# Normalisers kept on all 128 partitions instead of one row and a broadcast

### What is the reference?

```python
kv = x @ Wkv_a
c_kv, k_rope = kv[..., :512], rope(kv[..., 512:])
c_kv = c_kv * rsqrt(mean(c_kv * c_kv, -1, keepdims=True) + RMS_EPS) * kv_norm_w
k_nope, v = split(c_kv @ Wkv_b)                 # 16 heads, 128 + 128
scores = einsum('bqhd,bkhd->bhqk', q, k) / sqrt(192)     # causal mask
attn = softmax(scores)
out = einsum('bhqk,bkhd->bqhd', attn, v) @ Wo
x = layernorm(x + out)
x = layernorm(x + ffn(x))       # gated ffn, int8 weights, inner width 8192
```

### Which lines change?

In three stages the normaliser is computed on all 128 partitions from the sum in PSUM, and the float32 broadcast matmuls, with the copies of their results, are gone. PSUM banks of the broadcasts are dropped, and waits for the new buffers are added.

```diff
# latent projection
-    rstdB = ... ("rstdB", [1, 512], F32)
+    rstdB = ... ("rstdB", [128, 512], F32)
...
                     tok_ln = P.op("ACT", lambda e: e.activation(
-                        rstdB[:, :], pss[0:1, :], AF.Ln,
-                        bias=consts_sb[0:1, 0:1], scale=1.0 / 512.0),
-                        waits=[("pe", mm_tok["ss"]), t_c])
+                        rstdB[:, :], pss[:, :], AF.Ln,
+                        bias=consts_sb[:, 0:1], scale=1.0 / 512.0),
+                        waits=[("pe", mm_tok["ss"]), t_c] + rstd_free)
...
-                    tok_bc = P.op("PE", lambda e, rp=tt % 2: e.matmul(
-                        prr[rp][:, :], ones1f[:, :], rstdB[:, :], start=True, stop=True),
-                        waits=[("act", tok_ex)] + prr_free[tt % 2], inc="pe")
...
-                            kvnw_sb[:, oc:oc + 1], prr[rp][:, :],
+                            kvnw_sb[:, oc:oc + 1], rstdB[:, :],
                             ALU.mult, ALU.mult),
-                            waits=[("pe", tok_bc), t_kvnw] if oc == 0 else [],
+                            waits=[("act", tok_ex), t_kvnw] if oc == 0 else [],
                             inc="dve")
-                    prr_free[tt % 2] = [("dve", P.cnt["dve"])]
+                    ss_free = ss_free + [("dve", P.cnt["dve"])]
+                    rstd_free = [("dve", P.cnt["dve"])]
# attention
                         tok_dc = P.op("DVE", lambda e: e.tensor_copy(
-                            den_row[:, :], pden[0:1, :]), waits=[("pe", P.cnt["pe"])], inc="dve")
+                            dfull[:, :], pden[:, :]), waits=[("pe", P.cnt["pe"])], inc="dve")
                         pden_free = [("dve", tok_dc)]
                         tok_r = P.op("DVE", lambda e: e.reciprocal(
-                            rden[:, :], den_row[:, :]), inc="dve")
-                        tok_bc = P.op("PE", lambda e: e.matmul(
-                            pmisc[:, :], ones1f[:, :], rden[:, :], start=True, stop=True),
-                            waits=[("dve", tok_r)] + pmisc_free + pkn_free[0], inc="pe")
-                        pmisc_free = []
-                        pkn_free[0] = []
-                        tok_rr = P.op("DVE", lambda e: e.tensor_copy(
-                            rrep[:, :], pmisc[:, :]), waits=[("pe", tok_bc)], inc="dve")
-                        pmisc_free = [("dve", tok_rr)]
+                            rrep[:, :], dfull[:, :]), inc="dve")
# output projection and first layernorm
                 P.op("ACT", lambda e: e.activation(
-                    mrow[:, :], pmD[0:1, :], AF.Copy, scale=1.0 / 2048.0),
-                    waits=[("pe", tok_stats)])
+                    mrep[:, :], pmD[:, :], AF.Copy, scale=1.0 / 2048.0),
+                    waits=[("pe", tok_stats)] + bc_free)
+                bc_free = []
                 P.op("ACT", lambda e: e.activation(
-                    vrow[:, :], pvD[0:1, :], AF.Copy, scale=1.0 / 2048.0))
+                    rrepD[:, :], pvD[:, :], AF.Copy, scale=1.0 / 2048.0))
...
-                tok_bc1 = P.op("PE", lambda e: e.matmul(
-                    pb1[:, :], ones1f[:, :], mrow[:, :], start=True, stop=True),
-                    waits=[("act", tok_rstd)] + bc_free, inc="pe")
-                bc_free = []
-                tok_bc2 = P.op("PE", lambda e: e.matmul(
-                    pb2[:, :], ones1f[:, :], rstdD[:, :], start=True, stop=True), inc="pe")
-                tok_cm = P.op("DVE", lambda e: e.tensor_copy(mrep[:, :], pb1[:, :]),
-                              waits=[("pe", tok_bc2)])
-                tok_cr = P.op("DVE", lambda e: e.tensor_copy(rrepD[:, :], pb2[:, :]), inc="dve")
-                bc_free = [("dve", tok_cr)]
+                tok_cr = P.op("ACT", lambda e: e.activation(
+                    rrepD[:, :], rrepD[:, :], AF.Exp, scale=-0.5), inc="act")
+                bc_free = [("act", tok_cr)]
```

More of the change, by code:

```diff
@@ L445, in build_nc @@
                 sqRB = b.enter_context(nc.sbuf_tensor("sqRB", [64, 512], BF16))
-                rstdB = b.enter_context(nc.sbuf_tensor("rstdB", [1, 512], F32))
+                rstdB = b.enter_context(nc.sbuf_tensor("rstdB", [128, 512], F32))
                 rmB1 = b.enter_context(nc.sbuf_tensor("rmB1", [32, 512], F32))
@@ L452, in build_nc @@
                 pkr = b.enter_context(nc.psum_tensor("pkrB", [128, 512], F32))
-                prr = [b.enter_context(nc.psum_tensor(f"prrB{i}", [128, 512], F32)) for i in range(2)]
                 t_wk_ld = [P.dma("PL", wkva_sb[:, 576 * c:576 * (c + 1)], t_wkva[c])
@@ L461, in build_nc @@
                 ss_free = []
+                rstd_free = []
                 kr_free = []
-                prr_free = {0: [], 1: []}
                 raw_free = {0: [], 1: []}
@@ L551, in build_nc @@
                     ss_free = [("act", tok_ex)]
-                    tok_bc = P.op("PE", lambda e, rp=tt % 2: e.matmul(
-                        prr[rp][:, :], ones1f[:, :], rstdB[:, :], start=True, stop=True),
-                        waits=[("act", tok_ex)] + prr_free[tt % 2], inc="pe")
-                    prr_free[tt % 2] = []
                     for oc in range(4):
@@ L597, in build_nc @@
                 den_row = cph.enter_context(nc.sbuf_tensor("den_row", [1, 512], F32))
-                rden = cph.enter_context(nc.sbuf_tensor("rden", [1, 512], F32))
+                dfull = cph.enter_context(nc.sbuf_tensor("dfull", [128, 512], F32))
                 rrep = cph.enter_context(nc.sbuf_tensor("rrep", [128, 512], F32))
@@ L875, in build_nc @@
             sqD = [dph.enter_context(nc.sbuf_tensor(f"sqD{i}", [128, 512], BF16)) for i in range(2)]
[L876 to L879, removed]
+            m2rep = dph.enter_context(nc.sbuf_tensor("m2rep", [128, 512], F32))
             mrep = dph.enter_context(nc.sbuf_tensor("mrep", [128, 512], F32))
@@ L886, in build_nc @@
             pvD = dph.enter_context(nc.psum_tensor("pvD", [128, 512], F32))
-            pb1 = dph.enter_context(nc.psum_tensor("pb1", [128, 512], F32))
-            pb2 = dph.enter_context(nc.psum_tensor("pb2", [128, 512], F32))
             bank_free = {i: [] for i in range(4)}
@@ L957, in build_nc @@
                 P.op("ACT", lambda e: e.activation(
-                    mrow[:, :], pmD[0:1, :], AF.Copy, scale=1.0 / 2048.0),
-                    waits=[("pe", tok_stats)])
+                    mrep[:, :], pmD[:, :], AF.Copy, scale=1.0 / 2048.0),
+                    waits=[("pe", tok_stats)] + bc_free)
+                bc_free = []
                 P.op("ACT", lambda e: e.activation(
-                    vrow[:, :], pvD[0:1, :], AF.Copy, scale=1.0 / 2048.0))
+                    rrepD[:, :], pvD[:, :], AF.Copy, scale=1.0 / 2048.0))
                 tok_m2 = P.op("ACT", lambda e: e.activation(
-                    m2row[:, :], mrow[:, :], AF.Square), inc="act")
+                    m2rep[:, :], mrep[:, :], AF.Square), inc="act")
                 stat_free = [("act", tok_m2)]
                 tok_var = P.op("DVE", lambda e: e.tensor_sub(
-                    vrow[:, :], vrow[:, :], m2row[:, :]), waits=[("act", tok_m2)], inc="dve")
+                    rrepD[:, :], rrepD[:, :], m2rep[:, :]), waits=[("act", tok_m2)], inc="dve")
                 P.op("ACT", lambda e: e.activation(
-                    rstdD[:, :], vrow[:, :], AF.Ln, bias=consts_sb[0:1, 1:2]),
+                    rrepD[:, :], rrepD[:, :], AF.Ln, bias=consts_sb[:, 1:2]),
                     waits=[("dve", tok_var)])
-                tok_rstd = P.op("ACT", lambda e: e.activation(
-                    rstdD[:, :], rstdD[:, :], AF.Exp, scale=-0.5), inc="act")
-                tok_bc1 = P.op("PE", lambda e: e.matmul(
-                    pb1[:, :], ones1f[:, :], mrow[:, :], start=True, stop=True),
-                    waits=[("act", tok_rstd)] + bc_free, inc="pe")
-                bc_free = []
-                tok_bc2 = P.op("PE", lambda e: e.matmul(
-                    pb2[:, :], ones1f[:, :], rstdD[:, :], start=True, stop=True), inc="pe")
-                tok_cm = P.op("DVE", lambda e: e.tensor_copy(mrep[:, :], pb1[:, :]),
-                              waits=[("pe", tok_bc2)])
-                tok_cr = P.op("DVE", lambda e: e.tensor_copy(rrepD[:, :], pb2[:, :]), inc="dve")
-                bc_free = [("dve", tok_cr)]
+                tok_cr = P.op("ACT", lambda e: e.activation(
+                    rrepD[:, :], rrepD[:, :], AF.Exp, scale=-0.5), inc="act")
+                bc_free = [("act", tok_cr)]
                 for oc in range(16):
@@ L985, in build_nc @@
                         tmpD[:, :], r1[:, 512 * oc:512 * (oc + 1)], mrep[:, :]),
-                        waits=([("dve", tok_cr)] if oc == 0 else []) + h1_free[par])
+                        waits=([("act", tok_cr)] if oc == 0 else []) + h1_free[par])
                     h1_free[par] = []
@@ L993, in build_nc @@
                     h1_stores.append(t_st)
+                bc_free = bc_free + [("dve", P.cnt["dve"])]
```

### What did one profiled run look like?

The page is one execution under the profiler, slowest core; times in us unless marked ns, Lnnn a source line. Parts: engine busy times, 40 slices in busy tenths (PEclk is TensorE's granted clock), DMA queues, the critical chain, the costliest instruction groups (busy, mean ns, idle before and its releaser), DMA issues. The chain is left out here.

```text
span 9239.8 us, 99997 instructions; the slowest of 8 cores (9214.8 to 9239.8 us)
## 1 busy us (share of the span) xinstructions
PE 6973.2 (75%) x32544; PEld 2846.9 (31%) x32544; DVE 2616.1 (28%) x3948; ACT 2591.8 (28%) x3920; POOL 573.7 (6%) x1097
## 2 busy tenths in 40 slices
PE   2665757777777777777777774447988998988998
PEld 1222222222222222222222221113444444444443
DVE  0163223343433333434333332111102102112112
ACT  0211215445445554444455541110001100100100
POOL 1002210000000000000000000001100110110110
PEclk9998988888888888888888887878999999999999
DMA  7214430000000000000000003324443443443443
GB/s 96 46 39 65 71 65 7 8 7 7 6 8 5 7 8 7 8 6 6 8 6 6 8 6 102 113 99 137 155 159 141 151 158 147 151 155 146 152 159 138
DMA packets 240934, 639.25 MB, mean 69 GB/s; under 512 B 30320, under 2 KB 126704, under 8 KB 229104
## 3 DMA queue, kind: packets, MB, share of 16 engines
q0 software_dynamic: 154448, 514.20, 19.1%
q1 hardware_dynamic: 85984, 118.65, 3.9%
HBM read 453.75 MB, written 62.91 MB: 56 GB/s over the span
## 5 line engine op out<-in xcount | busy, mean ns | idle before, releaser
L777 ACT ACTIVATE ptb<-poolC,bias_sb 128x512 bf16<-128x512 f32 x2560 | 1758.9, 687 | 1270.9 <-PE poolC L768 1138.5
L784 DVE SCALAR_TENSOR_TENSOR ptb<-qpos_sb,kposc_sb,ptb 128x512 bf16<-128x512 f32 x1024 | 769.4, 751 | 2116.6 <-ACT ptb L777 2030.7
L806 PE MATMUL poC<-ptb,vtm_sb 128*128 128x512 bf16 x2560 | 996.3, 389 | 190.0 <-DVE ptb L784 189.2
L1071 PE MATMUL psG<-h1b,wgb 128*128 128x512 bf16 x4096 | 936.3, 382 | 112.4 <-DMA wub<-wu 85.9
L816 PE MATMUL pdenC<-ptb,ones_mat 128*128 128x512 bf16 x2560 | 984.6, 385 | 0.0
L1121 PE MATMUL psD<-fuse,wdb 128*128 128x512 bf16 x4096 | 891.5, 381 | 70.0 <-DMA wdb<-wd 68.2
L1077 PE MATMUL psU<-h1b,wub 128*128 128x512 bf16 x4096 | 925.8, 379 | 0.0
L754 PE MATMUL poolC<-qn_sb,knope_sb 128*128 128x512 bf16 x1280 | 510.1, 399 | 179.8 <-DMA o_scr<-ob_sb 179.8
L1085 ACT ACTIVATE tgE<-psG,sg_sb 128x512 bf16<-128x512 f32 x256 | 175.9, 687 | 1564.9 <-PE psU L1077 1564.9
L1090 DVE TENSOR_SCALAR tuE<-psU,su_sb 128x512 bf16<-128x512 f32 x256 | 192.2, 751 | 1462.6 <-PE psU L1077 1447.3
L1071 PEld LDWEIGHTS psG<-h1b,wgb 128*128 128x128 bf16 x4096 | 402.2, 98 | 607.5 <-issue 133.9
(11 more groups left out here) (147 smaller groups left out, 5689.3 us busy)
## 6 DMA issues: line engine op xcount, KB each, us to landing
wgb<-wg POOLq DMA_DIRECT2D x256, 512.0 KB, 3.5
wub<-wu POOLq DMA_DIRECT2D x256, 512.0 KB, 4.2
wdb<-wd POOLq DMA_DIRECT2D x64, 2048.0 KB, 7.6
xbB<-xf POOLq DMA_DIRECT2D x256, 128.0 KB, 6.7
wob<-wo_bf POOLq DMA_DIRECT2D x64, 512.0 KB, 3.7
xtile<-xq SPq DMA_DIRECT2D x64, 256.0 KB, 4.1
h_scr<-h1t SPq DMA_DIRECT2D x64, 256.0 KB, 2.3
h1f<-h_scr SPq DMA_DIRECT2D x64, 256.0 KB, 7.6
```

What stands on the lines that cost most here:

```text
L777: tok_e = P.op("ACT", lambda e, bk=bk: e.activation(ptb[bk][:, :], pool[bk][:, :], AF.Exp, bias=bias_sb[:, 0:1], scale=SSCALE), waits=[("p ...
L784: tok_m = P.op("DVE", lambda e, it=it, bk=bk, gq=gq: e.scalar_tensor_tensor(ptb[bk][:, :], qpos_sb[:, 512 * gq:512 * (gq + 1)], kposc_sb[: ...
L806: P.op("PE", lambda e, it=it, bk=bk, par_g=par_g, niter=niter: e.matmul(po[par_g][:, :], vtm_sb[:, 128 * it:128 * (it + 1)], ptb[bk][:, :] ...
L1071: P.op("PE", lambda e, c=c, par=par: e.matmul(psG[par][:, :], wgb[par][:, 128 * c:128 * (c + 1)], h1b[:, 512 * c:512 * (c + 1)], start=(c ...
```

### How fast was the old version?

| | us |
|---|---|
| time, median of 2 runs (9257.3 and 9310.8) | 9284.05 |
| the profiled execution's own time | 9241.7 |
| its span, slowest of 8 cores | 9239.8 |
| TensorE matmul busy | 6973.2 (75%) |
| VectorE busy | 2616.1 (28%) |
| ScalarE busy | 2591.8 (28%) |

### Did it help?

| | before | after |
|---|---|---|
| median of all executions, us (how many) | 9923.1 (10) | 9868.68 (11) |
| fastest execution, us | 9241.4 | 8945.4 |
| span of core 3 in the profiled execution, us | 9239.8 | 8931.5 |
| its granted TensorE clock | 0.892 | 0.905 |

What follows compares the result with a forecast made beforehand. The prediction took TensorE's in-order queue as the limit at the ends of attention's 64 query groups. Its terms summed to 286 us, taking 9284 to about 8998 us; it predicted 8995 us, range 8920 to 9070.

Steps and rivals of the forecast that it cites:

- 9284 becomes about 8998: Whole kernel: the summed gain of 286 us is taken from the 9284 us of the kernel before.
- Ends of groups inside a head: Attention, 48 ends: the 2.36 us wait and the 0.69 us copy go, 48 x 3.05 = 146 us.
- Ends of heads: Attention, 15 ends: the 4.44 us pause, 2.04 us of matmuls and a short gap go, 6.63 us each, 99 us.
- the guess: Attention, first matmuls of the next head: they escape part of the slow pace after the pause, 20 us.
- the strongest way to end slower: Reciprocal time grows with partitions: at three times 3.34 us, 428 us given back, about 9425 us; chance of slower 0.01.
- Output projection: Two broadcasts and two 0.69 us copies ahead of the normalisation go, 4 x 5.3 = 21 us.
- Latent projection: TensorE loses its broadcast but the next sum of squares waits for VectorE's multiplies; nothing counted.

### Why was the prediction right about the gain and wrong about the time?

The forecast was a drop of 289 us, from 9284 to 8995 us, in a range of 8920 to 9070 us. The drop was about right: the ratio of the executions without a lowered clock is 0.9651, and the fastest went from 9241.4 to 8945.4 us, 296 us less. The time was wrong: the median of all executions is 9868.68 us, and that of the kernel before 9923.1 us. The step that failed is "9284 becomes about 8998", where the gain of 286 us is taken from the time of the kernel before: it took the level of two executions of the kernel before, 9257.3 and 9310.8 us, as the level of all. Seven of its ten executions took 9889 us or more. In 12 of the 14 executions of the changed kernel whose cores are listed, a die or both had lower granted clocks, down to 0.772 against 0.905, and the range left no room for that. Why the clock was lowered in one execution and not in the next is open.

The main cause of the gain is that the end of each of attention's 64 query groups no longer sends the reciprocal of the softmax denominators through TensorE. Before the change TensorE stood idle for 4.44 us until the reciprocal was done and ran a float32 broadcast of 2.04 us, and VectorE copied the result back in 0.69 us. At the end of a head the key matmuls of the next head need none of this, yet they started only 0.15 us after the broadcast, since TensorE works its queue in order. Inside a head the next group's first score matmul waits for the store of the output tile, and broadcast and copy stood ahead of that store. With the attention part of the change alone the stage fell from 4238.3 to 3956.5 us, the same 282 us as with the whole change.

- Ends of groups inside a head, forecast 48 x 3.05 = 146 us: they gave 157.4 us, 3.28 us each. The reciprocal stayed on the path, since the next group's first matmul still waits for the store, 7.2 us in the mean. With the store on a semaphore of its own that wait was gone, and the stage took 424 us less than in the changed kernel.
- Ends of heads, forecast 99 us plus a guess of 20 us for a faster restart: 122.0 us. That is 8.13 us each, where the forecast without the guess had 6.63 us. After a head the first matmul that makes keys for the next one starts 6.49 us earlier, and its 64 key matmuls take 13.97 us instead of 16.46 us, but the value matmuls behind them take 0.85 us more. So the guess came near as the net of two things, of which it named one. When TensorE was held for the reciprocal again, by a one-column matmul, 6.11 of the 8.13 us came back.
- The reciprocal's time, which the strongest way to end slower had growing with the partitions: 3.35 us on 128 partitions against 3.34 us on one. That way out had nothing to stand on.
- Output projection, forecast 21 us: 29.8 us on core 3, but 12.3 and 11.2 us on cores 0 and 1, and 19.3 us in the mean over the cores 0 to 3. With the attention part of the change alone the stage stayed at 706.9 us in the mean of four cores, against 706.7 us in that of all eight before.
- Latent projection, forecast as no difference, a broadcast against a new wait of the next sum of squares for VectorE's multiplies: it lost 10.3 us on core 3, and no core before the change took over 554.3 us where none of the cores 0 to 3 after it took under 561.7 us. The step named the new wait and sized it at exactly what the broadcast had cost. With the wait taken away the stage took 484.7 us instead of 562.2 us, so two terms were hidden in the zero: 67 us gained, 77.5 us lost. Nothing needs the wait, and it costs twice, once as a pause of 5.1 instead of 1.6 us at each change of tile, and once in the slow matmuls behind it, 5.36 us for 16 in the mean instead of 3.61 us.

That the drop came so near is in part luck: the ends inside a head gave 11 us more than forecast, and the latent projection took about as much back.

The granted clock of attention rose from 0.85 to 0.88 on core 3. It was 0.87 on core 1 when TensorE was held for the reciprocal again, and 0.92 on core 3 with the store on its own semaphore. In the clock records of core 3 the stage has 2993 us at the full clock and 1247 us at half of it before the change, and 2990 and 968 us after it. So nearly all of the gain lies in time at half clock, in which part of the pauses and the slow matmuls behind them fall. The two paces are plain in the start times: at the end of a head before the change, behind 4.44 us of idle time and the broadcast, the key matmuls of 512 columns first started 0.427 us apart, at a granted clock of 0.50, and later 0.216 us apart, at 0.99. They are those of the two levels of 1.2 and 2.4 GHz. The Trainium skill, page "TensorE: Matmul & The Clock Gate", section "Wait — 56ns, not 53.3ns?", states 426.7 and 215.7 ns from start to start at the two levels; the trace agrees. The same page, section "HAM oscillation — how this bites in real kernels", tells of waits between bursts that make each burst start slow. By that rule the wait that is left inside a head would still be followed by slow matmuls, and it is, at a granted clock of 0.50; where the pause went altogether, at the head ends, the slow matmuls went too.

### What carries over to other kernels?

When a sum over partitions is made with a matrix of ones, every partition already holds it: compute the normaliser on all of them. Here the reciprocal took 3.35 us on 128 partitions and 3.34 us on one, and the copy 0.69 and 0.68 us, and no broadcast has to pass through TensorE's in-order queue. Price such a small matmul by what it makes the queue wait for, not by its own time. And when a chain is shortened, look for what keeps it on the path at all: here a store shared its semaphore with a load, and parting them was worth 424 us, more than the 282 us of the change in that stage, while a wait added for safety took back 77.5 us, all that one stage had gained and more.

### What did the runs show of the hardware that was not expected?

A one-column matmul that waits for the reciprocal, added at each group end, cost 14 us at the 48 ends inside a head, where TensorE was idle anyway. No run tells why.

In the same execution the cores 2 to 5 had a mean clock of 0.882 to 0.885 over their spans, and attention was slower still: core 3 took 4169.5 us against 4061.5 us on core 1. The trace of core 3 has stretches at a third granted level, 0.81, which core 1 has nowhere; they add up to 874 us of its attention stage. One of them, from the view of engine busy time in windows (its length in us, the us of TensorE, its weight loads, VectorE, ScalarE and GpSimd, then the granted clock, the DMA share and GB/s):

```profile
4531.00:4568.00 37.00, 31.09 (x273) 17.95 (x270) 15.35 (x18) 19.18 (x30) 0.00 (x0) 0.81 0.03 8
```

The same level stands in the profile of the changed kernel without the added matmul, on the cores 4 to 7 (about 1020 to 1120 us of the span), where matmuls of 512 columns then start 0.263 us apart. So the added matmul is not needed for it, and on the cores 0 to 3 of that execution it does not occur. What brings it on is open.
